# Attention values V in Strassen's form: seven block products of 256 columns instead of eight

### Which function is being tuned?

```python
x: (16, 512, 32, 32) float32                     # N = 1024 positions, C = 512 channels, 32 groups
h = group_norm(x, gn_w, gn_b)
q, k, v = split(einsum('bchw,oc->bohw', h, qkv_w) + qkv_b)      # each as (b, N, C)
attn = softmax(einsum('bnc,bmc->bnm', q, k) / sqrt(C), axis=-1)
h = einsum('bnm,bmc->bnc', attn, v)
out = x + einsum('bchw,oc->bohw', h, proj_w) + proj_b
```

### What does the change do?

V becomes two row halves (r) of seven block products for each of two tiles of 128 positions (i): 28 products of six matmuls, 168 matmuls of 256 columns for each batch. A product's matmuls write half of a PSUM bank. The operands of V from the weights are seven blocks (P1 to P7) instead of six rows; four of them are differences, made once in the first batch and kept in DRAM. ScalarE carries the partial sums between banks (`v_seed_u`, `v_seed_y`) and takes P7 out (`v_p7`); VectorE adds (`v_c22`, `v_c21`) into `res`, which is free in that stage. The high and low parts of V are made in twelve pieces of a row half: eight of 256 columns from PSUM and four of 512 columns from `res`. The orders of ScalarE and VectorE around V change accordingly, and the first outputs wait for each bank to be left (`bank_left`). The reciprocals stay on 128x512.

```diff
--- before.py
+++ after.py
...
-    V_BANKS = [0, 3, 2, 1, 4, 7, 6, 5]
+
+    V_ORDER = [(0, P1), (1, P1), (0, P7), (0, P6), (1, P7), (1, P6), (0, P2), (1, P2), (0, P5), (1, P5),
+               (0, P4), (1, P4), (0, P3), (1, P3)]
+    VN = 2 * len(V_ORDER)
+    V_MM = {(r, *ip): r * len(V_ORDER) + k + 1 for r in range(2) for k, ip in enumerate(V_ORDER)}
+    V_PARTS = [("c11", 0), ("c11", 1), ("c12", 0), ("c12", 1), ("low", 0), ("low", 1),
+               ("c11", 2), ("c11", 3), ("c12", 2), ("c12", 3), ("low", 2), ("low", 3)]
+    VPN = len(V_PARTS)
+    V_AT = {p: i + 1 for i, p in enumerate(V_PARTS)}
...
-        pv_hi, pv_lo = sb("pv_hi", [P, 6, C], F32R), sb("pv_lo", [P, 6, C], F32R)
-        sb("pad", [P, 2, C])
+        pv_hi, pv_lo = sb("pv_hi", [P, 7, 2, HC], F32R), sb("pv_lo", [P, 7, 2, HC], F32R)
...
             dve.wait_ge(h_full, at(b, CT, CT))
+            if not (isinstance(b, int) and b == 0):
+                dve.wait_ge(v_lod, at(b, VPN, 0))
...
-            def v_tile(m):
-                if m == 0:
+            def v_product(r, i, p):
+                s = 2 * r + i
+                if (r, i, p) == (0, 0, P1):
                     pe.wait_ge(pv_in, at(b, 32, 32))
-                    pe.wait_ge(s_ev, at(b, 8, 6))
-                if m == 1:
-                    pe.wait_ge(s_out7, at(b, 4, 4))
-                if m == 2:
-                    pe.wait_ge(s_add, at(b, 8, 7))
-                if m == 3:
-                    pe.wait_ge(s_ev, at(b, 8, 7))
-                if m == 6:
-                    pe.wait_ge(s_add, at(b, 8, 8))
-                if m == 7:
-                    pe.wait_ge(s_ev, at(b, 8, 8))
-                if m == 5 and nxt is not None:
-                    pe.wait_ge(stat, at(nxt, STATS, STATS - 1))
-                ms = slice(m % 4 * P, (m % 4 + 1) * P)
-                left, right = ((P1, P2), (0, 2)) if m < 4 else ((P5, P4), (0, 4))
-                for k in range(2):
-                    for t in range(2):
-                        mm = product(V_BANKS[m], (h_hi[:, left[k], t, ms], h_lo[:, left[k], t, ms]),
-                                     (pv_hi[:, right[k] + t, :], pv_lo[:, right[k] + t, :]),
-                                     k == 0 and t == 0, k == 1 and t == 1)
+                if p == P1:
+                    if r == 0:
+                        pe.wait_ge(s_ev, at(b, 8, 4 + i + 1))
+                    else:
+                        pe.wait_ge(v_lod, at(b, VPN, V_AT["c11", i]))
+                if p == P7:
+                    if r == 0:
+                        pe.wait_ge(s_out7, at(b, 4, 2 + i + 1))
+                    else:
+                        pe.wait_ge(v_out7, at(b, 4, i + 1))
+                    if (r, i) == (1, 1) and nxt is not None:
+                        pe.wait_ge(stat, at(nxt, STATS, 2 * CT + 2))
+                if p == P6:
+                    pe.wait_ge(v_seed, at(b, 8, 4 * r + i + 1))
+                if p == P5:
+                    pe.wait_ge(v_seed, at(b, 8, 4 * r + 2 + i + 1))
+                if p == P3:
+                    pe.wait_ge(v_add, at(b, 8, 4 * r + i + 1))
+                what = {P1: "a", P2: "a", P6: "u", P5: "u", P3: "u", P4: "y", P7: "e"}[p]
+                ms = slice(s * P, (s + 1) * P)
+                for t in range(2):
+                    mm = product(s_bank(i, what), (h_hi[:, p, t, ms], h_lo[:, p, t, ms]),
+                                 (pv_hi[:, p, t, :], pv_lo[:, p, t, :]), p in (P1, P7) and t == 0,
+                                 t == 1, seeded=True, cs=slice(0, HC))
                 mm.then_inc(v_mm, 1)
+
+            def bank_left(ch, j):
+
+                what = "auye"[j]
+                if what == "a":
+                    pe.wait_ge(v_lod, at(b, VPN, V_AT["c11", 2 + ch]))
+                if what == "u":
+                    pe.wait_ge(v_lod, at(b, VPN, V_AT["c12", 2 + ch]))
+                if what == "y":
+                    pe.wait_ge(v_add, at(b, 8, 6 + ch + 1))
+                if what == "e":
+                    pe.wait_ge(v_out7, at(b, 4, 2 + ch + 1))
+                    if ch == 1 and nxt is not None:
+                        pe.wait_ge(stat, at(nxt, STATS, STATS - 1))
 
...
-            for m in range(NT):
-                if nxt is not None and m == 1:
-                    pe.wait_ge(s_out7, at(b, 4, 4))
-                    group_mean_mm(pe, nxt, STAT_BANK)
-                if nxt is not None and m == 3:
-                    group_var_mm(pe, nxt, STAT_BANK)
-                v_tile(m)
+            for r in range(2):
+                for i, p in V_ORDER:
+                    if nxt is not None and (i, p) == (0, P5):
+                        pe.wait_ge(v_out7, at(b, 4, 2 * r + 2))
+                        if r == 0:
+                            group_mean_mm(pe, nxt, STAT_BANK)
+                        else:
+                            group_var_mm(pe, nxt, STAT_BANK)
+                    v_product(r, i, p)
...
+            def v_seed_u(r, i):
+                act.wait_ge(v_mm, at(b, VN, V_MM[r, i, P1]))
+                if r == 0:
+                    act.wait_ge(s_ev, at(b, 8, 6 + i + 1))
+                else:
+                    act.wait_ge(v_lod, at(b, VPN, V_AT["c12", i]))
+                nc.scalar.activation(ps[:, s_bank(i, "u"), 0:HC], ps[:, s_bank(i, "a"), 0:HC],
+                                     ACT.Copy).then_inc(v_seed, 1)
+
+            def v_seed_y(r, i):
+                act.wait_ge(v_mm, at(b, VN, V_MM[r, i, P6]))
+                if r == 0:
+                    act.wait_ge(s_add, at(b, 8, 6 + i + 1))
+                else:
+                    act.wait_ge(v_add, at(b, 8, 2 + i + 1))
+                nc.scalar.activation(ps[:, s_bank(i, "y"), 0:HC], ps[:, s_bank(i, "u"), 0:HC],
+                                     ACT.Copy).then_inc(v_seed, 1)
+
+            def v_p7(r, i):
+                act.wait_ge(v_mm, at(b, VN, V_MM[r, i, P7]))
+                if (r, i) == (0, 0):
+                    if before is None:
+                        act.wait_ge(pv_kept, PV_KEPT)
+                    else:
+                        act.wait_ge(fin, at(b, 2 * CT, 0))
+                nc.scalar.activation(res[:, 2 * r + i, 0:HC], ps[:, s_bank(i, "e"), 0:HC],
+                                     ACT.Copy).then_inc(v_out7, 1)
+
+            def v_hi_half(part, s):
+                if part == "low":
+                    act.wait_ge(v_add, at(b, 8, 4 * (s // 2) + 2 + s % 2 + 1))
+                else:
+                    act.wait_ge(v_mm, at(b, VN, V_MM[s // 2, s % 2, P2 if part == "c11" else P3]))
+                src, (m, cs) = v_part(part, s)
+                nc.scalar.activation(v_hi[:, m, cs], src, ACT.Copy).then_inc(v_hid, 1)
...
-            for m in range(Q):
-                v_hi_half(m)
-                exponentials(0, m)
-                p_hi_half(0, m)
-            for m in range(Q, NT):
-                v_hi_half(m)
+            v_seed_u(0, 0)
+            v_seed_u(0, 1)
+            v_p7(0, 0)
+            v_seed_y(0, 0)
+            v_p7(0, 1)
+            v_seed_y(0, 1)
+            v_hi_half("c11", 0)
+            v_hi_half("c11", 1)
+            exponentials(0, 0)
+            p_hi_half(0, 0)
+            exponentials(0, 1)
+            v_hi_half("c12", 0)
+            v_hi_half("c12", 1)
+            v_seed_u(1, 0)
+            v_seed_u(1, 1)
+            v_hi_half("low", 0)
+            v_p7(1, 0)
+            v_hi_half("low", 1)
+            v_seed_y(1, 0)
+            v_p7(1, 1)
+            v_seed_y(1, 1)
+            v_hi_half("c11", 2)
+            v_hi_half("c11", 3)
+            p_hi_half(0, 1)
+            v_hi_half("c12", 2)
+            v_hi_half("c12", 3)
+            v_hi_half("low", 2)
+            v_hi_half("low", 3)
+            exponentials(0, 2)
+            p_hi_half(0, 2)
+            exponentials(0, 3)
+            p_hi_half(0, 3)
             exponentials(1, 0)
+            p_hi_half(1, 0)
             exponentials(1, 1)
             if nxt is not None:
                 for j in range(CT):
                     normalize(act, nxt, j)
-            p_hi_half(1, 0)
+            p_hi_half(1, 1)
             exponentials(1, 2)
-            p_hi_half(1, 1)
             exponentials(1, 3)
             p_hi_half(1, 2)
...
+            def v_c22(r, i):
+                dve.wait_ge(v_mm, at(b, VN, V_MM[r, i, P5]))
+                dve.wait_ge(v_out7, at(b, 4, 2 * r + i + 1))
+                low = res[:, 2 * r + i, :]
+                nc.vector.tensor_tensor(low[:, HC:C], ps[:, s_bank(i, "u"), 0:HC], low[:, 0:HC],
+                                        ALU.add).then_inc(v_add, 1)
+
+            def v_c21(r, i):
+                dve.wait_ge(v_mm, at(b, VN, V_MM[r, i, P4]))
+                low = res[:, 2 * r + i, :]
+                nc.vector.tensor_tensor(low[:, 0:HC], ps[:, s_bank(i, "y"), 0:HC], low[:, 0:HC],
+                                        ALU.add).then_inc(v_add, 1)
+
+            def v_lo_half(part, s):
```

(164 more changed lines are left out.)

### What does the profiler show before the change?

How to read it: one execution, slowest core, us unless ns; L and a number is a source line. 1 busy time by engine, 2 the same in 40 slices (tenths; PEclk the granted TensorE clock), 3 DMA queues, 4 the chain that set the end, 5 groups by cost and what they waited for, 6 DMA issues and landing times.

```text
span 2015.9 us, 25726 instructions
## 1 busy us (share of the span) xinstructions
PE 2003.2 (99%) x8864; PEld 1659.7 (82%) x8864; DVE 1631.0 (81%) x2062; ACT 930.3 (46%) x1262; POOL 345.5 (17%) x321
## 2 busy tenths in 40 slices
PE   8999999999999999999999999999999999999999
PEld 6888888888888888888888888888888888888887
DVE  7697887978779688796978879787797887969777
ACT  6454444545345454444543445444454534545441
POOL 2040210302103030120402104021030210303001
PEclk9999999999999999999999999999999999999999
DMA  5422325134051431424223242331513305142131
GB/s 198 167 95 93 133 78 183 78 125 151 25 187 73 160 121 39 169 94 166 94 83 125 94 166 94 109 138 54 187 73 138 143 21 187 73 182 99 62 127 42
DMA packets 59160, 233.12 MB, mean 116 GB/s; under 512 B 3328, under 2 KB 3328, under 8 KB 50944
## 3 DMA queue, kind: packets, MB, share of 16 engines
q1 hardware_dynamic: 59008, 232.80, 31.5%
q0 software_dynamic: 128, 0.01, 0.0%
HBM read 192.43 MB, written 40.37 MB: 115 GB/s over the span
## 4 chain that ended last, share of the span: by engine, by line
PE 99%; DMA 1%; DVE 0%; SPq 0%; issue 0%
PE ps L351 33%; PE ps L352 33%; PE ps L353 33%; DMA xs_b<-in_x 1%; PE ps L399 0%; DVE bn L238 0%; SPq L376 0%; PE ps L266 0%; PE ps L246 0%; DVE xs_b L930 0%; DVE ps L926 0%; DVE dmean L253 0%; SPq L416 0%; DVE dsq L257 0%; DVE dvar L259 0%
## 5 line engine op out<-in xcount | busy, mean ns | idle before, releaser
L351 PE MATMUL ps<-pt_hi,v_hi 128*128 128x512 f32 x1024 | 398.3, 389 | 0.0
L352 PE MATMUL ps<-pt_lo,v_hi 128*128 128x512 f32 x1024 | 398.3, 389 | 0.0
L353 PE MATMUL ps<-pt_hi,v_lo 128*128 128x512 f32 x1024 | 398.3, 389 | 0.0
L351 PE MATMUL ps<-g_hi,h_hi 128*128 128x512 f32 x896 | 348.5, 389 | 0.0
L352 PE MATMUL ps<-g_lo,h_hi 128*128 128x512 f32 x896 | 348.5, 389 | 0.0
L353 PE MATMUL ps<-g_hi,h_lo 128*128 128x512 f32 x896 | 348.5, 389 | 0.0
L1063 POOL PARTITION_ALL_REDUCE tot<-acc x32 | 70.3, 2197 | 1285.4 <-DVE acc L893 1285.4
L353 PEld LDWEIGHTS ps<-pt_hi,v_lo 128*128 128x128 f32 x1024 | 192.3, 188 | 39.9
L351 PEld LDWEIGHTS ps<-pt_hi,v_hi 128*128 128x128 f32 x1024 | 192.3, 188 | 39.8
L352 PEld LDWEIGHTS ps<-pt_lo,v_hi 128*128 128x128 f32 x1024 | 192.3, 188 | 39.8
L893 DVE TENSOR_TENSOR acc<-acc,st 128x512 f32<-128x512 f32 x192 | 138.9, 723 | 86.2 <-ACT st L696 74.1
(11 more groups left out here) (125 smaller groups left out, 3165.6 us busy)
## 6 DMA issues: line engine op xcount, KB each, us to landing
res<-in_x SPq DMA_DIRECT2D x31, 1024.0 KB, 5.5
wm_hi<-wm_keep SPq DMA_DIRECT2D x15, 1792.0 KB, 7.5
wm_lo<-wm_keep SPq DMA_DIRECT2D x15, 1792.0 KB, 11.4
pv_hi<-pv_keep SPq DMA_DIRECT2D x16, 1536.0 KB, 6.4
pv_lo<-pv_keep SPq DMA_DIRECT2D x16, 1536.0 KB, 9.7
xs_b<-in_x SPq DMA_DIRECT2D x17, 1024.0 KB, 5.0
xs_a<-in_x SPq DMA_DIRECT2D x16, 1024.0 KB, 4.8
ob<-in_x SPq DMA_DIRECT2D x15, 1024.0 KB, 7.0
```

The lines of the kernel that those rows point to most:

```text
L351: nc.tensor.matmul(ps[:, bank, :], lh, rh, start=first, stop=False, skip_group_check=seeded)
L352: nc.tensor.matmul(ps[:, bank, :], lh, rl, start=False, stop=False, skip_group_check=seeded)
L353: return nc.tensor.matmul(ps[:, bank, :], ll, rh, start=False, stop=last, skip_group_check=seeded)
```

### What were the times without the change?

| | before |
|---|---|
| time, median of 3 runs | 2020.57 us (2015.67 to 2021.84) |
| the profiled execution's own time | 2017.67 us |
| its span in the trace | 2015.9 us |
| TensorE matmul (PE) busy | 2003.2 us, 99%, 8864 matmuls |
| TensorE weight load (PEld) busy | 1659.7 us, 82% |
| VectorE (DVE) busy | 1631.0 us, 81%, 2062 instructions |
| ScalarE (ACT) busy | 930.3 us, 46%, 1262 instructions |
| GpSimd (POOL) busy | 345.5 us, 17% |
| chain that ended last | PE 99% |
| granted TensorE clock, mean | 0.997 of full speed |

### What was predicted before the run?

TensorE was taken to bound the kernel: 2020 us, less 32 for V's shorter stream, plus 15 for stops (about 11 in G, 4 in the first batch), about 2003 us, range 1985 to 2038.

### Did it help?

The kernel needs nearly the same time, 0.47% less.

The changed kernel takes 2009.29 us (median of 7 runs, 2006.57 to 2012.34) against 2020.57 us (also 7 runs). The comparison of the single runs gives 0.9953 of the time before, with a 95% interval of 0.9939 to 0.9967; the two medians are 11 us apart. The kernel is about half a per cent faster. The profiled executions are 2017.67 us before and 2012.0 us after; runs of one kernel differ by some 8 us, mostly in the setup and the first batch, where TensorE's clock stands at half for a varying time (the mean granted clock of a run of before is 0.999 at 2013.92 us and 0.995 at 2022.17 us; in the trace of before it is 0.69 from 37.4 to 48 us).

A forecast was written before the change was run, and what follows sets the result against it.

The forecast's parts named there:

- The step of a narrow matmul: TensorE in V: 256-column matmuls step at about 0.118 us with the load hidden, removing 2.0 us a batch, 32 us in all.
- The load as a rival: In V: loads can't hide behind 256 columns, each pair takes 0.19 us, V 32 us, kernel about 2180 us; slower overall 0.24.
- The stop in G: In G: VectorE's divisions come some 4 us late for a product's bank, losing 0.5 to 1 us a batch, about 11 us.
- V itself: In V: TensorE flows without stopping, about a microsecond of margin before P3, the first product needing a VectorE addition.
- The first batch: In the first batch: seven blocks of V's weights add perhaps 4 us.
- The last batch: At the last batch's outputs: the prediction named no loss of its own there.

### Why was the prediction right, and where its steps were off?

The prediction said 2003 us, faster, as a stream of TensorE that gets shorter less stops that VectorE brings. The kernel got faster, to 2009.29 us from 2020.57. The main cause is the stream in V, the stage that multiplies h with the product of V's and the projection's weights: V went from 22.25 to 20.60 us a batch, 26.3 us in all, and most of that is given back because VectorE comes late. Step by step:

**The step of a narrow matmul: right, a little short in size.** Forecast: from one matmul to the next 0.118 us for 256 columns, with the weight load hidden, so that V loses 2.0 us a batch. The trace shows 0.120 us, and V lost 1.65 us a batch, 5.7 us less over the run than forecast; 168 matmuls in 16 batches at 0.002 us each make up 5 us of that. Seven products for eight would by themselves be worth an eighth of 21.8 us, 2.7 us; the rest is lost because a matmul of half the columns takes more than half the time (0.120 against 0.227 us). With V's matmuls on 128 columns the step fell only to 0.111 us, so 256 columns is about the narrowest that pays here. The Trainium skill, "TensorE: Matmul & The Clock Gate", section "LDWEIGHTS (loading the stationary operand)", gives a load's time as its columns divided by 1.2, in ns; by that, a load of 128 columns is estimated at 107 ns. The floor of 111 ns agrees with this estimate, though no run here changes the loads, so that they set the floor is not shown. The Trainium skill, "TensorE: Matmul & The Clock Gate", section "Back-to-back issue gap", says that the load and the matmul of a pair both set the spacing, with about 131 ns for 512 columns and 81 ns for 128. That half the columns took only 0.009 us off the step fits the sentence; the figures do not fit, as 0.227 and 0.111 us were measured here, and the measurement decides.

**The load as a rival: not so.** The strongest case on the other side was that the load can't hide behind 256 columns. If each pair had taken the 0.19 us of a load record, V would have grown to 32 us. The record is not the time that a load holds up the next: with 128 columns the loads follow one another at 0.111 us, and their records are still 0.19 us long.

**The stop in G: right in size, wrong in its path, and its cause only in part.** G is the first stage of a batch (h with the product of Q's and K's weights). Its matmuls write banks that VectorE's divisions of the outputs of the batch before have to have read. Forecast: VectorE has 3.9 us more work in V, so that the divisions come some 4 us late; a product of G waits for a bank that they leave, and 0.5 to 1 us is lost a batch. Measured: they begin 4.65 us behind G's first matmul instead of 0.39, and G is 19.71 us instead of 19.04, 10.0 us in all. With each reciprocal on 64 of 512 columns the changed kernel has G at 19.04 us again and takes 2000.15 us, while the kernel before with the same edit stays where it was (1.0003 of its time). So VectorE's lateness makes the stop, and only after the change.

The path is another one than the prediction's. The product that stops (P6, one of the seven block products of G, in its second half) waits for a seed, a partial sum that ScalarE copies to the next bank. This seed stands in ScalarE's queue behind one that waits 4.33 us for a sum of VectorE's, and that sum stands behind the divisions. That the size of the loss came out by another path is partly luck.

The cause is the added work together with where it stands. VectorE is busy for 3.6 us more a batch, close to the forecast, but its time is not simply the sum of its work: in V it takes its instructions in a fixed order and waits for pieces that TensorE and ScalarE deliver. With V's eight additions cut to 16 of 256 columns the kernel took 2010.02 us with G at 19.70 us, as VectorE just waited longer for the next piece. With the full work and only two shifts (subtractions of the maximum from scores) moved from behind V's last pieces into the waits between them, the divisions began 1.8 us earlier, G was 19.04 us and the kernel took 1996.66 us. So the order decides whether G stops. The divisions are still 2.83 us behind G's start then, against 0.39 before the change. How those 2.4 us divide between the added work and TensorE's coming to G 1.6 us sooner after the start of V is not shown.

**V itself: right.** It was forecast to flow with about a microsecond of margin up to P3, the first product that needs an addition of VectorE's. In a usual batch that addition ends 7.3 us behind V's first matmul and P3 begins at 8.85 us; no product of V waits for VectorE or ScalarE in any batch.

**The first batch: 4 us forecast for making seven blocks of weights.** S, the scores, takes 2.4 us more in the first batch: ScalarE waits 2.67 us for the differences of V's weight blocks, and its seed for S comes late. What the setup adds can't be told from its spread.

**The last batch: missed.** The prediction stopped at the stops of a usual batch and put the last one at nothing. In it all low parts of the exponentials are wanted within the first tile of the second outputs, so VectorE's lateness stops TensorE there too: it stands still for 3.7 us, then steps at 0.43 us under a granted clock of 0.50, and the outputs take 50.35 us instead of 43.68. With the two shifts moved they took 45.76 us. These 6.7 us and the 5.7 us that V fell short are the two misses in size; G and the first batch came out 1.0 and 1.6 us cheaper than forecast.

Taken together: -26.3 us in V, +10.0 in G, +6.7 in the last outputs, +2.4 in the first S and +0.4 in the other outputs are -7 us. The interval of the measured ratio spans -12 to -7 us; the rest may be the spread of the setup, which no run here settles.

### What carries over to other kernels?

When one engine's stage gets shorter, look at what the engines beside it did in that stage: an engine with a fixed order of instructions that now waits for new small pieces needs other work placed between them, or that work is late at the next point where the first engine needs it. Price narrow matmuls by their steps and expect a floor, not by their columns: here 512, 256 and 128 columns stepped at 0.227, 0.120 and 0.111 us. And price the last batch by itself, where lateness that a usual batch hides can stop TensorE: here it cost 6.7 us.

### What did the hardware show that was not expected?

Some instructions of VectorE that ran beside GpSimd's all-reduce over partitions took longer than usual, and others did not. After the change, VectorE's timeline has one subtract on 128x1024 that ran during such a reduce, and its neighbour that didn't:

```profile
1117.48 3.49 POOL L1218 PARTITION_ALL_REDUCE tot<-acc  x1 [10.02 <-issue]
...
1117.96 3.08 DVE L1040 TENSOR_TENSOR pt_lo<-st,pt_hi 128x1024 fp32r<-128x1024 f32 x1
...
1122.58 1.22 DVE L1040 TENSOR_TENSOR pt_lo<-st,pt_hi 128x1024 fp32r<-128x1024 f32 x1 [0.21 <-ACT pt_hi L803]
```

The first took 3.08 us, the second 1.22. With each reciprocal of the changed kernel cut to 64 of 512 columns, two such subtracts came beside the reduce of the last batch and took 4.28 us; at that place the changed kernel has a full reciprocal, which took 3.34 us beside the reduce, its usual time, and the two subtracts behind it took 2.29 us. That the reduce is what slows them rests on their coincidence alone; no run leaves the reduce out.
